# A two-layer decoder: the last two experts joined with the gated convolution, the convolution by taps, normalisations in two steps, and queries rotated in three blocks

**Profile.** The page is one execution under the profiler, slowest core; times in us unless marked ns, Lnnn a source line. Parts: engine busy times, 40 slices in busy tenths (PEclk is TensorE's granted clock), DMA queues, the critical chain, the costliest instruction groups (busy, mean ns, idle before and its releaser), DMA issues.

```text
span 1494.2 us, 20908 instructions
## 1 busy us (share of the span) xinstructions
PE 1338.2 (90%) x7618; PEld 890.5 (60%) x7618; DVE 839.6 (56%) x1780; ACT 739.2 (49%) x1878; POOL 273.3 (18%) x286
## 2 busy tenths in 40 slices
PE   5988888899999998999999849897999999999863
PEld 3656655555566576666776638775556556556441
DVE  3677676566766634566364444322654665765744
ACT  3778677575757541110111013212776676675751
POOL 3333233001000004011000021101222223223122
PEclk8999998999999999999999969999999999999985
DMA  6012001200000001011121031100000000000000
GB/s 220 1 61 90 20 1 41 93 1 1 1 1 1 2 1 32 8 48 57 64 80 58 8 123 61 60 1 1 1 1 1 1 1 1 8 1 1 8 1 14
DMA packets 11844, 43.78 MB, mean 29 GB/s; under 512 B 4497, under 2 KB 7313, under 8 KB 9313
## 3 DMA queue, kind: packets, MB, share of 16 engines
q1 hardware_dynamic: 10304, 40.21, 7.3%
q0 software_dynamic: 1008, 2.17, 0.5%
q10 hardware_dynamic: 432, 0.07, 0.0%
HBM read 41.40 MB, written 1.05 MB: 28 GB/s over the span
## 4 chain that ended last, share of the span: by engine, by line
PE 72%; DVE 12%; ACT 8%; issue 6%; POOL 2%; DMA 0%; POOLq 0%; ACTq 0%; DVEq 0%
PE banks L1525 35%; PE banks L1703 8%; PE banks L1691 7%; PE banks L1682 6%; PE banks L1809 4%; PE banks L1577 2%; ACT work L907 2%; ACT work L867 1%; PE banks L1813 1%; PE banks L1788 1%; DVE a_nm L1129 1%; DVE x_nm L1165 1%; PE banks L1825 1%; DVE stats L1102 1%; POOL rstd L718 1%
## 5 line engine op out<-in xcount | busy, mean ns | idle before, releaser
L915 ACT ACTIVATE work<-banks 128x512 f32<-128x512 f32 x256 | 140.9, 598 | 146.5 <-PE banks L1691 145.2
L907 ACT ACTIVATE work<-banks,x_nm 128x512 f32<-128x512 f32 x256 | 174.0, 692 | 38.8 <-DVE x_nm L1165 38.4
L1525 PE MATMUL banks<-XT,fold 128*96 128x256 f32 (+1 forms) x736 | 179.9, 385 | 6.8 <-DVE work L1352 5.2
L1165 DVE TENSOR_REDUCE x_nm<-banks 128x2 f32<-128x1024 f32 x128 | 156.0, 1219 | 51.5 <-PE banks L1682 50.9
L1691 PEld LDWEIGHTS banks<-ident,work 128*128 128x128 f32 x1024 | 110.1, 141 | 120.8 <-issue 79.2
L1691 PE MATMUL banks<-ident,work 128*128 128x128 f32 x1024 | 145.4, 283 | 21.0 <-ACT work L897 10.5
L1525 PEld LDWEIGHTS banks<-XT,fold 128*96 128x96 f32 (+1 forms) x736 | 119.3, 172 | 47.8 <-issue 11.8
L1682 PE MATMUL banks<-side,work 64*128 64x512 f32 x512 | 145.9, 645 | 0.6 <-ACT work L907 0.6
L822 POOL TENSOR_TENSOR work<-work 96x512 f32<-96x512 f32 x64 | 84.7, 1324 | 270.9 <-DVE work L1352 270.9
L1703 PE MATMUL banks<-work,kvr 128*64 128x256 f32 x1024 | 129.0, 395 | 1.1 <-DVE work L1182 1.1
L867 ACT ACTIVATE work<-banks,a_nm 128x256 f32<-128x256 f32 x256 | 118.4, 487 | 21.2 <-DVE a_nm L1129 18.7
(11 more groups left out here) (217 smaller groups left out, 2149.3 us busy)
## 6 DMA issues: line engine op xcount, KB each, us to landing
staged<-in_chunks SPq DMA_DIRECT2D x8, 2176.0 KB, 8.6
staged<-in_m_experts SPq DMA_DIRECT2D x8, 1344.0 KB, 5.9
work<-in_d_w SPq DMA_DIRECT2D x2, 1024.0 KB, 11.5
X<-in_x SPq DMA_DIRECT2D x4, 256.0 KB, 4.5
work<-in_d_win SPq DMA_DIRECT2D x1, 1024.0 KB, 8.1
out_x<-X SPq DMA_DIRECT2D x4, 256.0 KB, 2.1
work<-in_a_wq SPq DMA_DIRECT2D x1, 512.0 KB, 4.1
work<-in_a_wk SPq DMA_DIRECT2D x1, 512.0 KB, 6.5
```

The lines of the kernel that those rows point to most:

```text
L907: ins = act.activation(x_P[:, i % 3, a, :], view(scores, 2, LC)[:, a, :], ACT.Exp, bias=x_nm[:, i % 4, a:a + 1], accum_out=x_rs[:, i % 4, ...
L915: free(act.activation(turned(i, a), view(e, LT, P), ACT.Copy), e)
L1165: dve.tensor_reduce(x_nm[:, i % 4, :], view(e, 2, LC), AX.X, ALU.max, negate=True)\
L1525: ins = pe.matmul(o, l, r, start=(n == 0), stop=(n == len(pairs) - 1))
```

**Old kernel.**

- time, median of 3 runs: 1496.72 us (1496.66 to 1506.06)
- profiled execution, its own time: 1496.06 us
- its span in the trace: 1494.2 us
- TensorE (PE) busy: 1338.2 us, 90%
- VectorE (DVE) busy: 839.6 us, 56%
- ScalarE (ACT) busy: 739.2 us, 49%
- GpSimd (POOL) busy: 273.3 us, 18%
- mean granted clock of TensorE: 0.955

**Task.**

```python
x = x + attn0(layernorm(x))               # differential attention, 16 heads
x = x + xattn0(layernorm(x), ctx)         # latent cross-attention, no rotation of the queries
x = x + moe0(layernorm(x))                # 8 experts f, each applied to all tokens, and a shared one
x = x + mamba1(layernorm(x))
x = x + xattn1(layernorm(x), ctx)         # the same, queries rotated
x = x + ffn1(layernorm(x))                # rounded to fp8

# mamba1
h = rmsnorm(x)
xp, z = split(h @ W_in.T)                 # 512 and 512
xc = causal depthwise convolution of xp, 4 taps, + conv_b
x = x + (silu(xc) * silu(z)) @ W_out.T
x = x + relu(rmsnorm(x) @ W_mlp1.T) @ W_mlp2.T

# xattn1
q_big = (x @ Wq.T per head) @ w_kc_q      # 192 per head
q_big = q_big * cos + rotate_half(q_big) * sin
scores = (q_big @ W_qr) (kv_rope @ W_kr)^T; attn = softmax(scores)
```

**Modification.**

- The experts 6 and 7 go batch by batch (`ORDER`) where before all experts went one after the other; a batch is through the experts two steps after the batch before it. `m_WX` has three buffers.
- From the 30th step of the experts on, the second layer's normalisations, input projections, convolutions and gate products are put into the list (`inner`), and the rest of that block follows in a list by hand (`rest`), with the weight folds of the second latent attention late in it.
- The convolution is a step for each of the four taps (`d_conv`), and within a tap a column block waits for its own former tap alone. The second SiLU and GpSimd's gate product are steps of their own (`d_silu`, `d_gate`).
- Each normalisation is two steps: `norm` (statistics) and `scale` (which waits for the inverse root).
- The queries of a pair of heads are made as three blocks of 128 rows: 128 of each head's 192 rows, and the 64 that are left of both heads together. `r_g` with `a` = 0 makes two blocks, with `a` = 1 one. `fold_y` writes its weights in that layout.
- Ahead of either latent attention only batch 0 is transposed; the others follow inside it.

```diff
+ORDER = [(f, b) for f in range(6) for b in range(4)] + [(f, b) for b in range(4) for f in (6, 7)]
+PLACE = {e: i for i, e in enumerate(ORDER)}
...
         ahead = AHEAD[L]
-        for b in range(NB):
-            add("xt", "BE"[L], b)
+        add("xt", "BE"[L], 0)
         add("kv_turn", L, 0)
...
-        for i in range(n + 7):
+        for i in range(n + 8):
+            if i % H == 4 and i // H + 1 < NB:
+                add("xt", "BE"[L], i // H + 1)
...
-    m = [(f, b) for f in range(NE) for b in range(NB)]
+    m = ORDER
+    both = lambda kind, b: [("norm", kind, b), ("scale", kind, b)]
+    inner = {30: both("D", 0) + both("G", 0), 31: [("xt", "G", 0), ("d_x", 0)],
+             32: [("d_conv", 0, 0), ("d_z", 0), ("norm", "D", 1), ("d_conv", 0, 1), ("scale", "D", 1),
+                  ("norm", "G", 1), ("d_conv", 0, 2), ("scale", "G", 1)],
+             33: [("xt", "G", 1), ("d_x", 1), ("d_conv", 0, 3), ("d_silu", 0)],
+             34: [("d_conv", 1, 0), ("d_z", 1), ("norm", "D", 2), ("d_conv", 1, 1), ("scale", "D", 2),
+                  ("norm", "G", 2), ("d_conv", 1, 2), ("scale", "G", 2), ("d_gate", 0)],
+             35: [("d_out", 0), ("xt", "G", 2), ("d_x", 2), ("norm", "H", 0), ("d_conv", 1, 3), ("scale", "H", 0),
+                  ("d_silu", 1)],
+             36: [("d_z", 2), ("norm", "D", 3), ("d_conv", 2, 0), ("scale", "D", 3), ("norm", "G", 3),
+                  ("d_conv", 2, 1), ("scale", "G", 3), ("d_gate", 1)]}
...
-    for b in range(NB):
-        add("norm", "G", b)
-    for t in range(NB + 3):
-        if t < NB:
-            add("xt", "G", t)
-            add("d_x", t)
-            add("d_z", t)
-        if 1 <= t < NB + 1:
-            folds(1, t - 1, 0)
-        if 1 <= t <= NB:
-            add("d_out", t - 1)
-            add("norm", "H", t - 1)
...
+    rest = [("xt", "H", 0), ("d_m1", 0, 0), ("d_m1", 0, 1),
+            ("d_out", 1), ("norm", "H", 1), ("d_conv", 2, 2), ("scale", "H", 1), ("d_conv", 2, 3), ("d_silu", 2),
+            ("xt", "G", 3), ("d_x", 3), ("d_m2", 0), ("norm", "E", 0), ("d_conv", 3, 0), ("scale", "E", 0),
+            ("d_z", 3), ("d_conv", 3, 1), ("d_gate", 2), ("d_conv", 3, 2),
+            ("xt", "H", 1), ("d_m1", 1, 0), ("d_conv", 3, 3), ("d_silu", 3), ("d_m1", 1, 1),
+            ("d_out", 2), ("norm", "H", 2), ("scale", "H", 2), ("fold", 0, 0), ("fold", 0, 1), ("d_gate", 3),
+            ("d_m2", 1), ("norm", "E", 1), ("scale", "E", 1), ("xt", "H", 2), ("d_m1", 2, 0), ("d_m1", 2, 1),
+            ("d_out", 3), ("norm", "H", 3), ("scale", "H", 3), ("fold", 0, 2), ("fold", 0, 3),
+            ("d_m2", 2), ("norm", "E", 2), ("scale", "E", 2), ("fold", 1, 0), ("fold", 1, 1),
+            ("xt", "H", 3), ("d_m1", 3, 0), ("d_m1", 3, 1), ("fold", 1, 2), ("fold", 1, 3),
+            ("d_m2", 3), ("norm", "E", 3), ("scale", "E", 3),
+            ("fold", 2, 0), ("fold", 2, 1), ("fold", 2, 2), ("fold", 2, 3),
+            ("fold", 3, 0), ("fold", 3, 1), ("fold", 3, 2), ("fold", 3, 3)]
...
# VectorE, the convolution
+            def d_conv_(e):
+
+                _, b, j = e
...
                 for c in range(DI // P):
-                    link(dve.tensor_scalar(d_C[:, b % 2, c, :], d_XP[:, b % 2, c, 0:S], d_conv[:, c, 0:1], None,
-                                           ALU.mult))
-                for j in range(1, TAPS):
-                    for c in range(DI // P):
-                        ins = dve.scalar_tensor_tensor(out=d_C[:, b % 2, c, :], in0=d_XP[:, b % 2, c, j:j + S],
...
+                    x, w = d_XP[:, b % 2, c, j:j + S], d_conv[:, c, j:j + 1]
+                    if j == 0:
+                        ins = dve.tensor_scalar(d_C[:, b % 2, c, :], x, w, None, ALU.mult)
+                    else:
+                        dve.wait_ge(dve_step, tap[b, j - 1, c])
+                        ins = dve.scalar_tensor_tensor(out=d_C[:, b % 2, c, :], in0=x, scalar=w,
+                                                       in1=d_C[:, b % 2, c, :], op0=ALU.mult, op1=ALU.add)
...
# VectorE, the rotation
-                q = view(e, 2, S, rows=QH)
-                n = 2 * (j % 2) + a
-                dve.tensor_tensor(r_R[:, n], q, r_cos, ALU.mult)
+                c, q = rotated(a), view(e, 2 - a, S)
+                dve.tensor_tensor(r_R[:, j % 2, c, :], q, r_cos[:, 0:2 - a, :], ALU.mult)
                 for half in range(2):
-                    ins = dve.tensor_tensor(r_M[:, n, half, :], q[:, 1 - half, :], r_sin[:, half, :], ALU.mult)
+                    to, of = slice(64 * half, 64 * half + 64), slice(64 - 64 * half, P - 64 * half)
+                    ins = dve.tensor_tensor(r_M[to, j % 2, c, :], q[of], r_sin[to, 0:2 - a, :], ALU.mult)
...
# TensorE, the queries
-                o = view(e, 2, S, rows=QH)
-                for half in range(2):
-                    ins = group(o[:, half, :], [(Y[:, k, 2 * g + a, half * QH:(half + 1) * QH], batch(b)[:, k])
-                                                for k in range(KD)])
+                o = view(e, 2 - a, S)
+                for c in range(2 - a):
+                    ins = group(o[:, c, :], [(Y[:, k, g, 2 * a + c, :], batch(b)[:, k]) for k in range(KD)])
...
# ScalarE, the folded weights
                 for h in range(2):
-                    n = 4 * c + 2 * a + h
                     src = view(e, 2, 512)[:, h, 0:KD * DCQ].rearrange("p (k q) -> p k q", k=KD)
-                    ins = act.activation(Y[:, :, n, :], src, ACT.Copy)
+                    act.activation(Y[:, :, g, 2 * h, :], src[:, :, 0:P], ACT.Copy)
+                    for x in range(2):
+                        at = 64 * x + 32 * h
+                        ins = act.activation(Y[:, :, g, 1, at:at + 32], src[:, :, P + 32 * x:P + 32 * x + 32],
+                                             ACT.Copy)
```

More of the change, by code:

```diff
@@ L124, in schedule @@
     add("a_v", 0)
-    for i in range(n + 5):
+    for i in range(n + 6):
         b, at = divmod(i, H)
@@ L142, in schedule @@
             add("norm", "B", (i - 20) // H)
+        if i >= 21 and (i - 21) % H == 0:
+            add("scale", "B", (i - 21) // H)
         if b + 1 < NB:
@@ L145, in schedule @@
                 add("norm", "A", b + 1)
+            elif at == 3:
+                add("scale", "A", b + 1)
             elif at == 5:
@@ L220, in latent @@
                 add("norm", nxt, (i - 22) // H)
+            if i >= 23 and (i - 23) % H == 0:
+                add("scale", nxt, (i - 23) // H)
             if i < n and i % H == H // 2 and i // H + 1 < NB:
@@ L366, in decoder @@
     norm_no = {e[1:]: n for n, e in enumerate(e for e in steps if e[0] == "norm")}
+    gh = [e[1:] for e in steps if e[0] == "norm" and e[1] in "GH"]
+    gh_no = {e: n for n, e in enumerate(gh)}
     xt_no = {e[1:]: n for n, e in enumerate(e for e in steps if e[0] == "xt")}
@@ L415, in decoder @@
         Z = carve(fold, 0, KD, H * DC)
-        Y = carve(fold, 0, KD, H, DCQ)
-        N = carve(fold, KD * H * DCQ, H, 2, DC, rows=QH)
+        Y = carve(fold, 0, KD, H // 2, 3, P)
+        N = carve(fold, KD * H * DCQ, H, 2, DC)
         U = carve(fold, KD * H * DCQ + H * 2 * DC, H // 2, D)
@@ L422, in decoder @@
         x_Q = carve(work, 15872, PAIRS, S)
[L423 to L426, removed]
+        r_R = carve(work, 9728, 2, 3, S)
+        r_cos = carve(work, 11776, 2, S)
+        r_sin = carve(work, 12288, 2, S)
+        r_M = carve(work, 12800, 2, 3, S)
         kv = carve(fold, 2048, NB * LT, DC)
@@ L687, in _ @@
                 sp.dma_start(staged[:, c % 2, :], d["chunks"][4 + c]).then_inc(chunk_loaded[1][c], 16)
-                if c == 1:
+                if c == 3:
+                    full(sp, ("d_out", NB - 1))
                     sp.dma_start(r_cos, d["r_cos"]).then_inc(r_tables, 16)
@@ L991, in d_m1, with fold_n @@
                 free(act.activation(d_M[:, b % 2, 4 * half:4 * half + 4, :], view(e, 4, S), ACT.Relu), e)
+            def fold_n(e):
+                _, lay, c = e
+                rows = (QH, P)[lay]
+                full(act, e)
+                free(act.activation(N[0:rows, 4 * c:4 * c + 4], view(e, 4, 2, DC, rows=rows), ACT.Copy), e)
             def fold_y(e):
@@ L1049, in _ @@
                     "kv_turn": kv_turn, "x_q": x_q, "r_q": x_q,
-                    "fold_n": copy_to(lambda e: N[:, 4 * e[2]:4 * e[2] + 4], 4, 2, DC, rows=QH),
+                    "fold_n": fold_n,
                     "fold_l": copy_to(lambda e: L, 4, DC),
@@ L1068, in _ @@
         def _(dve):
-            chain = [0]
+            chain, tap = [0], {}
             def link(ins):
@@ L1080, in norm @@
                 if kind in "GH":
+                    if kind == "G":
+                        dve.wait_ge(normed, TB * (norm_no[("D", b)] + 1))
                     for t in range(TB):
@@ L1088, in norm @@
                             link(ins)
[L1089 to L1097, removed]
                     return
@@ L1104, in norm, with scale @@
```

(68 more changed lines are left out.)

108 lines of the change are left out of this document (54 added, 54 removed).

**Effect.** New time over old: 0.9663, so faster.

| | before | after |
|---|---|---|
| time, median | 1496.72 us | 1448.32 us (1447.22 to 1450.01) |
| ratio, 95% interval | | 0.9663 (0.9624 to 0.9701) |
| span of the profiled execution | 1494.2 us | 1445.4 us |
| PE / DVE / ACT / POOL busy | 1338.2 / 839.6 / 739.2 / 273.3 us | 1306.7 / 867.8 / 744.2 / 261.9 us |
| mean granted clock | 0.955 | 0.964 |

The account below looks back on a forecast made before the run. TensorE was taken to bound the kernel except where a stage starts; 31 (idle time) + 4 (clock) + 12 (query matmuls) = 47 us off 1496.72 gave 1450 us, range 1430 to 1474.

Parts of the forecast that it names:

- TensorE bounds the kernel except where a stage starts: Whole kernel: TensorE is the limit except at stage starts; end of experts and start of second gated convolution idle 44.6 us.
- Some 70% of the idle time comes back, 31 us, and 4 us by the clock.: Last experts joined with second layer's gated convolution: 31 of 44.6 idle us return, some 4 us more from faster projections.
- the forecast's 35: Experts joined with gated convolution: 31 us of idle time back plus 4 us by the clock.
- TensorE no longer falls to a lower clock.: Second layer's input projections: 0.316 us each against 0.237 in the later chain, so some 4 us saved.
- Six matmuls for a pair of heads in place of eight: Last latent attention's queries: 64 matmuls of 0.2375 us fewer over 32 pairs, 15 us, of which 12 us counted.
- Fewer waits for inverse roots: nothing.: Waits for normalisations' inverse roots: fewer of them, left at nothing in the sum.
- The way to a slower kernel, VectorE starved by taps: Joined stretch: tap-crowded VectorE starves TensorE, clock stays low, costing 50 us, near 1517 us; chance of slower 0.03.

**Why the prediction was right in its total, and wrong in its terms.**

The kernel went from 1496.72 to 1448.32 us, and 1450 was forecast. The stage from the experts to the second latent attention fell from 445.7 to 424.0 us, the second latent attention from 375.8 to 360.2, and all ahead of the experts from 581.1 to 570.8. **The outcome has three main causes, each with what taking it back alone cost: normalisations in two steps (27 us), the convolution joined with the last experts (21.9 us), and three query blocks for a pair of heads in place of two halves for each head (28 us as the list stands).** The last price holds a cost that the change itself brings: it also starts the last block's work (the fp8 network, which runs inside the second latent attention) at step 24 of a batch, not 23, which the section on the change does not name. With that work at step 23 in both, halves cost 8.8 us in their stage, 5.3 over the kernel. Transposes inside the latent attentions add at most a little (taking them back costs 4.7, not clear of noise). These do not add up to the 48.4 us gained, since each was measured with the others in place; how they overlap was not resolved.

- *"TensorE bounds the kernel except where a stage starts; the start of the gated convolution has 44.6 us of idle time."* Right about the place. With the experts one after another and the convolution behind them, as before, in the changed kernel, the stops of 11.1 and 10.1 us were there again, and the stage took 442.2 us, not 424.0. It is not the whole: see the queries and the normalisations below.
- *"Some 70% of the idle time comes back, 31 us, and 4 us by the clock."* Mis-sized. TensorE's idle time in the stage fell from 42.75 to 23.38 us, by 19.4, and joining alone is worth 18.2 us of the stage. The step that failed was to read room on VectorE as room in the list. Every engine works its part of the list in order, so a step that is not ready holds those behind it: GpSimd's gate product stood behind inverse roots of a later batch (5.21 us of TensorE's time), and ScalarE's copy for batch 3 behind a SiLU that waited for taps, which stood on VectorE behind an output projection not yet computed (7.24 us). Moving three such steps, with the same work, took another 14.8 us out of the stage and 11.9 off the kernel. With 18.2 that is 33 us: the forecast's 35 were nearly there to be had, and the change took half.
- *"TensorE no longer falls to a lower clock."* Only partly. The mean granted clock from 825 to 994.8 us was 0.96, so part of that stretch ran at the lower of its two levels, 1.2 and not 2.4 GHz; after the two stops 16 matmul records took 6.37 and 5.26 us, against 3.62 elsewhere. With the stops gone it was 1.00. The Trainium skill, TensorE: Matmul & The Clock Gate, Part 1, says that the gate goes by how busy the array has lately been; here the trace agrees, as the slow groups follow the stops.
- *"Six matmuls for a pair of heads in place of eight: 15 us of TensorE's work, 12 on the path."* Both steps failed, and the result is near by luck. The work is twice as much: the price of 0.2375 us is that of a record, and each of the 64 matmuls leaves two, so 128 records or 30.4 us; the lines of these matmuls cover 27.0 us less. And most of it is not on the path: with halves and the last block's work at step 23 the stage took 370.3 us, with TensorE idle for 10.3; with blocks 361.5, idle for 21.2. So 8.8 of some 30 us showed. The stage fell by 15.6 us in all, which looks like the forecast's 15 us of matmuls and is not: 375.8 to 370.3 came with the halves still there, the rest with the blocks. With the work at step 24, where the change put it, halves cost 29.1 us, nearly all of TensorE's extra work. So the blocks also spare the kernel a clash of 19 us that the change would otherwise have made.
- *"Fewer waits for inverse roots: nothing."* This is the largest miss. VectorE's waits for them were 27.4 us over the kernel before at its layer normalisations, at most 1.2 us each, and off TensorE's account, so they were priced at zero. With the scaling put back directly behind the statistics 14.7 us of them came back, and the kernel took 27 us more, 19.6 up to the experts and 7.8 in the second latent attention. In that run TensorE waited longer for VectorE (21.3 us, not 14.5, in the first attention), and ScalarE's exponentials longer for VectorE's maxima (39.3 us, not 34.5), so what stands in VectorE's queue delays the chain, though TensorE is covered for most of the span. That this is all of the 27 us is not shown: the experts began at 590.4 us there, 9.3 later than in the kernel before, which had one step too, so part of the price seems to come from other parts of the change; which ones is open.
- *The way to a slower kernel, VectorE starved by taps:* it did not come. VectorE was busy 71.39 of 169.80 us in that window, and the reordered list ran the same load in 155.90 us.

So the total was right by luck: the join was valued 13.3 us too high (35 forecast, 21.7 in its stage), and that was made good by some 10 us ahead of the experts, which had no term, and by 3.6 us more than the forecast's 12 in the second latent attention.

The reason that the halves clash with the last block's work is shown only in part. With halves at step 24 a scaling of two tiles on VectorE took 4.00 us, until three GpSimd instructions of 1.37, 0.71 and 1.68 us were over; at step 23 it took 1.68, beside one of 1.37. The Trainium skill, SBUF — State Buffer, "Who interferes with whom", says that VectorE's faster tensor-scalar modes and GpSimd take one pair of ports in turn, each for a whole instruction; the trace agrees, and shows that it can last over several of GpSimd's instructions. This comes twice and is some 5 us of the 19; the rest stays open.

**What to carry to other kernels.**

Where every engine works through one list in order, price an overlap by what stands in front of each step in each queue, not by busy shares: nearly half of what the join could give (14.8 of 33 us) hung on three steps in the list. A short wait on an engine that has idle time (VectorE was busy for 56% of the span) is not free if that engine feeds the chain; putting 14.7 us of such waits back cost 27 us. Before a busy time is divided by a count, set the count beside the instructions that the program issues: here two records stood for one matmul, and a term came out at half. And a part of a change that is measured by undoing it can carry the cost of another part, here a shift by one step that only the old layout felt, so undo the two together before giving either its price.

**What the hardware showed that was not expected.**

- VectorE's scaling of two 128x256 tiles took 0.61 us (874.13), but 2.69 beside GpSimd's gate product of 2.46 us (862.10), and in the kernel with halves a scaling of the same size, 0.73 us alone (880.92 in the kernel after), took 4.00 beside three GpSimd instructions of 3.76 us in all. Reductions from the banks kept their 1.22 us.
- A matmul of 256 columns in 32-bit floats left two records of 0.2375 us each at a granted clock of 1.00. One with 128 output rows took no longer than one with 96 (eight records in 1.99 and 1.90 to 1.97 us), so packing the left-over rows of two heads into one block saved a quarter of them.
- After a stop of 5.21 us, 16 matmul records took 6.37 us where 3.62 is the rule, so the stop cost about 8 us, not 5.
